# Low-rank weights made on ScalarE and GpSimd, and the first scratch rows requested ahead of four loads, in an eight-core recurrent block kernel

## The chip, the cores and the metric

The kernel runs as one program on the eight cores of one Trainium2 chip. The metric is device time of the slowest core in microseconds (us), the median of several runs; lower is better. The engines are called as in the profile: PE is TensorE, with PEld its weight loads, DVE is VectorE, ACT is ScalarE, POOL is GpSimd and SP is SyncE, whose queue issues most of the DMA transfers.

## The reference

Two layers, each of the form x + s * silu(g), on an input of 2 sequences of 2048 tokens of width 256. Cut to what matters here:

```python
# layer 0: s is a Mamba block and an MLP, g a gated MLP with 4-bit weights
xn = layernorm(x)
xc = silu(causal_conv4(xn1 @ in_proj) + conv_b)       # 512 channels
dt, Bm, Cm = split(xc @ x_proj); dt = softplus(dt @ dt_proj + b)
h = exp(dt * A) * h + dt * Bm * xc                     # 16 states a channel, over all tokens
y = sum(h * Cm) + D * xc;  s = (y * silu(z)) @ out_proj ...
g = silu(fp4_linear(silu(fp4_linear(xn, w_gate)) * fp4_linear(xn, w_up), w_down))
# fp4: blocks of 16 scaled by their largest entry / 6 and rounded to the 4-bit grid
# layer 1: s is attention; g is three pairs of linear layers with
w = (q / 7.5 - 1) * scale;  y = x @ w.T + bias + (x @ la.T) @ lb.T      # 6 of them, 256 x 256, rank 32
```

## The kernel before

Each core owns 256 tokens of both sequences. The recurrence of layer 0 needs the state that the tokens before them leave, so each core first computes that state over up to 1792 earlier tokens of each sequence ("the part before"), and then its own tokens in chunks of 128. What the tokens of a core have fewer of than 1792 is masked by `preal`.

**The part before.** It goes in 8 blocks of 448 tokens (4 for each sequence). For a block: statistics of its rows on VectorE (`stats`, L850, L853) from a load into one of two buffers `px`; ten tiny operations on GpSimd that turn statistics into scale and bias (`small`, L691), done for block 0, for blocks 1 and 2, and for blocks 3 to 7 in one go each; normalisation on ScalarE (`xhat`, L730); transposes on PE (L812); scale and bias on ScalarE (`u`, L740); a mask on GpSimd (`real`, L701); a convolution as 64 matmuls on PE (`conv`, L820; its weights are made once on GpSimd, `tap`, L709); SiLU (`xc`, L757) with a table load behind it; the projection (`xp`, L828, L881); the step sizes `dt` (L831) with a softplus made of twenty ScalarE activations (L767, L773, L777, L781, L785) and four sums on PE (`sum`, L840); a running sum and the product that drives the state (`later`, L897, and `w`, L902) on VectorE.

Then the block's 32 **steps**: 16 states n in 2 halves. A step takes one row of the projection, spread over the 128 partitions (`pbrow`), times the drive, on GpSimd (L718; for n = 1, 5, 9 and 13 PE spreads the row and VectorE multiplies, L654, L910); ScalarE makes the decays (L796, at most three ahead); VectorE multiplies and accumulates (L919). There are 8 buffers for the products and 3 for the rows. SyncE loads the rows from a scratch in DRAM. The work that prepares block k + 1 is put between the steps of block k by tables of places (`BEFORE_ACT` and so on: a name and the step ahead of which it stands, counted from the block's start).

**Ahead of the steps** stands a set-up, whose order is written out by hand for each engine: block 0's preparation, the 4-bit quantisation of `w_gate`, `w_up` and `w_down` (in `gate_raw` and `down_raw`: largest entries, division, rounding, and scaling back, L292 to L298 and L2150 to L2161 on VectorE, L1993 and L2000 on GpSimd), the turning of the quantised weights (in 14 pieces, transposed into PSUM on PE, L2091, and copied out by ScalarE, L2047; the semaphore `turn_out` counts them), and the six low-rank weights of layer 1: PE multiplies `la` by `lb` (`fold`, L2080), VectorE keeps the product (L2176), makes weights of the integers (L2169), scales them (L2171) and adds the product (L2183).

The buffers of the steps (`pwb`, `pbrow`, `pstate` and the second `pdrive` and `plater`) lie over those of the set-up (`gate_raw`, `down_raw`, `mark`, `small`, `lora_scale`, `lb_raw`), so a row can be loaded only when what lies there is used up: SyncE and the other engines wait for all 14 turned weights and all low-rank work (`LORA_DONE`) before the first step.

## Time and profile before

| | |
|---|---|
| median of 3 runs | 950.89 us (950.18 to 954.0) |
| the profiled execution | 959.75 us, its span 958.0 us (core 6, the slowest) |
| busy: PE, DVE, ACT, POOL | 691.1, 706.9, 606.0, 610.6 us |
| the part before, its steps | from 121 us |

The profile is of one execution. It gives each instruction with its start and length, and for idle time of an engine what ended it (the releaser). An engine's share of busy time is an average over the whole program; what one edit is worth is read where it stands.

### The profile page before, as it was taken

How to read it: one execution, taken by the hardware profiler on the slowest of the kernel's cores; microseconds unless marked ns; L12 is line 12 of the kernel's file. 1: busy time of each engine (PE TensorE's matmuls, PEld its weight loads, DVE VectorE, ACT ScalarE, POOL GpSimd, SP SyncE). 2: the span in 40 equal slices, each digit the busy share in tenths (PEclk: the TensorE clock that was granted, in tenths of full speed). 3: DMA queues.
4: the chain of work that ended last, by engine and by line, in shares of the span. 5: the costliest groups of instructions: out<-in, count | busy, mean ns of one | idle time of the engine just before them, and what ended most of it. 6: DMA issues, size and time to landing. Idle time of an engine off the chain costs nothing. (4 is left out here: it accounts for less than half of the span.)

```text
span 958.0 us, 9002 instructions; the slowest of 8 cores (937.0 to 958.0 us)
## 1 busy us (share of the span) xinstructions
PE 691.1 (72%) x2016; PEld 376.3 (39%) x2016; DVE 706.9 (74%) x1713; ACT 606.0 (63%) x1156; POOL 610.6 (64%) x396
## 2 busy tenths in 40 slices
PE   1888756997997988979779771440446787686885
PEld 1544322443443433424334220220334566465653
DVE  1889675868948859978779699577799988794132
ACT  1026058788768779897877797577556776373322
POOL 2583089798577667987778775939765855660110
PEclk9997967885886877969979886665679699798988
DMA  7601321516212012111111111110111111110000
GB/s 184 191 1 40 100 80 39 126 49 183 48 39 69 29 40 68 39 49 39 48 39 40 50 41 44 32 30 20 66 55 43 58 29 61 33 45 1 1 0 22
DMA packets 43142, 51.98 MB, mean 54 GB/s; under 512 B 10374, under 2 KB 37442, under 8 KB 42962
## 3 DMA queue, kind: packets, MB, share of 16 engines
q1 hardware_dynamic: 41602, 51.03, 18.9%
q10 hardware_dynamic: 1488, 0.40, 0.3%
q14 instruction: 36, 0.29, 0.1%
q8 instruction: 16, 0.26, 0.1%
HBM read 50.59 MB, written 0.82 MB: 54 GB/s over the span
## 5 line engine op out<-in xcount | busy, mean ns | idle before, releaser
L718 POOL TENSOR_TENSOR pwb<-pdrive,pbrow 128x896 f32<-128x896 f32 x192 | 395.1, 2093 | 142.9 <-DVE pwb L919 79.1
L796 ACT ACTIVATE y_ps<-plater,aneg 128x448 f32<-128x448 f32 x342 | 207.8, 624 | 104.9 <-DVE pwb L919 101.2
L919 DVE SCALAR_TENSOR_TENSOR pwb<-y_ps,pwb 128x448 f32<-128x448 f32 x342 | 204.0, 620 | 70.9 <-ACT y_ps L796 51.9
L820 PE MATMUL bank<-pu,pconv 128*128 128x448 f32 x384 | 163.1, 584 | 3.6 <-POOL pu L701 3.6
L919 DVE SCALAR_TENSOR_TENSOR pwb<-unit,pwb 128x448 f32<-128x448 f32 x170 | 105.6, 621 | 24.7 <-ACT unit L796 16.0
L796 ACT ACTIVATE unit<-plater,aneg 128x448 f32<-128x448 f32 x170 | 105.9, 623 | 24.2 <-DVE pwb L919 18.7
L820 PEld LDWEIGHTS bank<-pu,pconv 128*128 128x128 f32 x384 | 77.9, 205 | 86.9 <-issue 81.6
L1493 POOL TENSOR_TENSOR drive<-wx,rows 128x1024 f32<-128x1024 f32 x32 | 76.0, 2376 | 36.5 <-DVE unit L1687 29.1
L654 PE MATMUL unit<-pxp,ident 16*128 16x448 f32 x64 | 43.1, 762 | 65.5 <-DVE pwb L910 65.5
L1687 DVE TENSOR_TENSOR_SCAN unit<-unit,drive 128x512 f32<-128x512 f32 x64 | 76.3, 1220 | 12.7 <-ACT unit L1235 10.0
L910 DVE TENSOR_TENSOR pwb<-pdrive,unit 128x896 f32<-128x896 f32 x64 | 69.2, 1081 | 9.6 <-issue 9.6
L1235 ACT ACTIVATE unit<-dt,aneg 128x254 f32<-128x254 f32 x128 | 54.5, 465 | 0.8
L998 PE MATMUL y_ps<-ident,hc 128*128 128x128 f32 x256 | 40.1, 313 | 20.6 <-DVE hc L1695 20.6
L820 PE MATMUL unit<-pu,pconv 128*128 128x448 f32 x128 | 52.1, 562 | 0.0
L840 PE MATMUL bank<-psoft,ident 128*128 128x448 f32 x96 | 51.6, 623 | 0.0
L654 PEld LDWEIGHTS unit<-pxp,ident 16*128 16x128 f32 x64 | 11.9, 231 | 89.2 <-issue 87.2
L998 PEld LDWEIGHTS y_ps<-ident,hc 128*128 128x128 f32 x256 | 34.2, 162 | 28.2 <-DVE hc L1695 24.6
L1695 DVE TENSOR_TENSOR hc<-unit,rows 128x512 f32<-128x512 f32 x64 | 42.8, 683 | 0.8
L840 PE MATMUL bank<-pdrive,ident 128*128 128x448 f32 x48 | 29.1, 694 | 19.2 <-ACT psoft L781 18.5
L831 PE MATMUL bank<-pxp,w_dt 16*128 16x448 f32 x48 | 33.5, 836 | 10.8 <-DVE pxp L881 10.4
L1244 ACT ACTIVATE carry<-unit 128x4 f32<-128x4 f32 x64 | 10.1, 169 | 45.4 <-DVE unit L1703 45.3
L820 PEld LDWEIGHTS unit<-pu,pconv 128*128 128x128 f32 x128 | 25.3, 197 | 25.5 <-issue 25.5
(306 smaller groups left out, 1269.6 us busy)
## 6 DMA issues: line engine op xcount, KB each, us to landing
pbrow<-before_rows SPq DMA_DIRECT2D x96, 224.0 KB, 3.1
rows<-rows_scratch SPq DMA_DIRECT2D x32, 256.0 KB, 3.3
px<-in_before_dram SPq DMA_DIRECT2D x13, 448.0 KB
w_f<-in_L_attn_ffn_w_dram SPq DMA_DIRECT2D x2, 1024.0 KB
w_l<-in_L_ffn_qweights_dram SPq DMA_DIRECT2D x1, 1536.0 KB, 8.7
lora_scale<-in_L_ffn_scales_dram SPq DMA_DIRECT2D x2, 768.0 KB, 7.8
w_in<-in_L_attn_in_proj_w_dram SPq DMA_DIRECT2D x2, 512.0 KB, 9.6
psoft<-in_L_attn_conv_w_dram SPq DMA_DIRECT2D x1, 1024.0 KB, 18.6
```

Source lines behind the costliest of these rows:

```text
L654: nc.tensor.matmul(pwide[:, 0:BLK], ident[0:NS, n:n + 1].to_broadcast([NS, P]), pxp[k % 2][0:NS, :], start=True, stop=True).then_inc(b_pe, 1)
L718: nc.gpsimd.tensor_tensor(dst, w, row, ALU.mult).then_inc(b_wb_pool, 1)
L796: nc.scalar.activation(pdecay[q % NDEC][:, 0:BLK], plater[k % 2][:, g, 0:BLK], ACT.Exp, scale=aneg[:, g, n:n + 1]).then_inc(b_decay, 1)
L820: last = t.matmul(pbank[name, k][:, 0:BLK], pconv[:, j, tap, g * P:(g + 1) * P], pu[:, j, NTAP - 1 - tap:NTAP - 1 - tap + BLK], start=(j = ...
L840: last = t.matmul(pbank[f"dt{g}", k][:, 0:BLK], one[:, :], part, start=(n == 0), stop=(n == 3))
L910: v.tensor_tensor(*wb_operands(s), ALU.mult).then_inc(b_wb_dve, 1)
L919: v.scalar_tensor_tensor(pwb[s % NWB][:, j, :], pdecay[(2 * s + j) % NDEC][:, 0:BLK], 1.0, pwb[s % NWB][:, j, :], ALU.mult, ALU.mult, accu ...
L998: last = t.matmul(y_ps[j][:, g * P:(g + 1) * P], hc[n % NPROD][:, g * B + j, :], ident[:, :], start=False, stop=(n == NS - 1), is_transpos ...
L1235: last = a_.activation(u[:, k * TOK:(k + 1) * TOK].rearrange("p (b t) -> p b t", b=B)[:, :, 1:TC], dt[p][:, g, :].rearrange("p (b t) -> p ...
L1493: g_.tensor_tensor(drive[n % 2][:, :, :].rearrange("p (g b) t -> p g b t", b=B), wx[p][:, :, :].rearrange("p g (b t) -> p g b t", b=B), ro ...
L1687: v.tensor_tensor_scan(u[:, :], u[:, :], d, 0.0, ALU.mult, ALU.add).then_inc(S["scan_done"], 1)
L1695: v.tensor_tensor(hc[n % NPROD][:, 4 * half:4 * half + 4, :].rearrange("p (g b) t -> p g b t", b=B), unit_of(ch, n, half)[:, :].rearrange( ...
```

## The change

It does five things. (1) Of the low-rank work only the folds' matmuls stay where they were: ScalarE copies the folds out and makes weights of the integers, GpSimd scales and adds, with one operation for three weights each. (2) The scratch is laid out anew, so that the rows and `pstate` lie over the first `gate_raw` alone, the other buffers over the rest, and there are two `lora_scale`, both loaded at once; engines wait for what lies under the buffer they write. (3) The rows of block 0 are requested after four of the turned weights; the loads of blocks 4 to 7 for the statistics, which stood ahead of them, stand between the rows, and their statistics between the steps of block 0 (`DVE_ONCE`). (4) `small` for blocks 3 to 7 moves on GpSimd from ahead of step 14 to ahead of step 40 (block 1). (5) In the set-up PE transposes block 0 ahead of the folds and turns weights later, and other pieces change their order.

```diff
-POOL_ONCE = [(14, ("small", 2))]
+POOL_ONCE = [(40, ("small", 2))]
+DVE_ONCE = [(2, ("stats", 4)), (12, ("stats", 5)), (20, ("stats", 6)), (28, ("stats", 7))]
...
+        pstate = psb("pstate", [P, B, NBLK_B, DG, NS])
+        pbrow = [psb(f"pbrow{k}", [P, BLK]) for k in range(NBROW)]
+        pwb = [psb(f"pwb{k}", [P, 2, BLK]) for k in range(NWB)]
         pdrive.append(psb("pdrive1", [P, DG, BLK]))
         plater.append(psb("plater1", [P, DG, BLK + 1]))
-        pwb = [psb(f"pwb{k}", [P, 2, BLK]) for k in range(NWB)]
-        pbrow = [psb(f"pbrow{k}", [P, BLK]) for k in range(NBROW)]
-        pstate = psb("pstate", [P, B, NBLK_B, DG, NS])
...
-        lora_scale = psb("lora_scale", [P, NLIN // 2, KD, D])
-        lb_raw = psb("lb_raw", [LR, NLIN, D])
+        psb("between", [P, (NWB * 2 * BLK + NBROW * BLK + B * NBLK_B * DG * NS) - (3 * NGP * D + KD * IQ + 9 * P)])
+        lora_scale = [psb(f"lora_scale{k}", [P, NLIN // 2, KD, D]) for k in range(2)]
+        lb_raw = mark[0:LR, 0:NLIN * D].rearrange("p (i d) -> p i d", i=NLIN)
...
+        PX_AT = {(0, 4): 4, (0, 8): 5, (0, 11): 6, (0, 15): 7, (1, 6): NBLK, (1, 12): NBLK + 1,
+                 **{(k, 2): NBLK + k for k in range(2, NBLK - 3)}}
...
         def before_sp(sp, early):
             todo = list(early)
-            sp.wait_ge(turn_out, N_TURNS)
-            sp.wait_ge(lora_deq, LORA_DONE)
+            sp.wait_ge(turn_out, 2 * KD)
             for k in range(NBLK):
+                if k == 1:
+                    sp.wait_ge(w_out_done, out_of("add1"))
                 for n in range(NS):
-                    if n == 2 and k + 3 < NBLK:
-                        px_load(sp, NBLK + k)
+                    if (k, n) in PX_AT:
+                        px_load(sp, PX_AT[k, n])
...
             elif name[:3] == "exp":
...
+                if k == 1:
+                    act.wait_ge(w_out_done, out_of("lora1"))
...
@@ gpsimd, set-up
                 pool_tap(pool, 2)
+                pool_tap(pool, 3)
                 divide(0)
-                pool_tap(pool, 3)
                 pool_small(pool, 1)
                 divide(1)
                 unscale(0)
+                lora_scaled(0)
                 divide(2)
                 unscale(1)
+                lora_added(0)
                 pool_front(pool, "real", 1)
                 unscale(2)
+                lora_scaled(1)
+                lora_added(1)
...
@@ scalar, set-up
+                    if (name, k) == ("near", 0):
+                        for i in range(NLIN):
+                            keep_fold(i)
+                    if (name, k) == ("u", 1):
+                        dequant(0)
+                        dequant(1)
                     if (name, k) == ("dt0", 0):
-                        turns(0, 4)
                         act.wait_ge(small_in, 16 * (len(load_small) + len(load_gate) - 1))
+                    if (name, k) == ("ln1", 0):
+                        turns(0, 2)
+                    if (name, k) == ("ln2", 0):
+                        turns(2, 4)
...
@@ tensor, set-up
-                pe.wait_ge(first_in, 16 * len(load_first))
-                for i in range(NLIN):
-                    fold(i)
                 for name, k in SET_UP_PE:
-                    if name == "xp":
+                    if name == "conv0":
+                        pe.wait_ge(first_in, 16 * len(load_first))
+                        for i in range(NLIN):
+                            fold(i)
+                    if name == "sum0":
                         turns(0, 4)
-                    if name == "sum0":
-                        turns(4, 8)
-                    if name == "sum2":
-                        turns(8, N_TURNS)
                     pe_front(pe, name, k)
+                turns(4, N_TURNS)
...
@@ vector, set-up
-                for i in range(NLIN):
-                    keep_fold(i)
...
-                lora_half(0)
-                add_folds(0)
...
-                        dve_stats(dve, 4)
-                lora_half(1)
-                add_folds(1)
-                for n in range(5, NBLK):
-                    dve_stats(dve, n)
```

How the order of instructions moves is shown at three places; the rows are the program's, in order on one engine, with what an instruction waits for in brackets (`before_dve` is VectorE's count, `before_pe` PE's, `before_wb_pool` that of the products on GpSimd).

SyncE's queue before, from the load of block 3 (the first `px` rows) to the first rows of block 0 (`pbrow`):

```order
L595 DMA px<-in_before_dram 112x4x256 [waits before_pe]
...
L613 DMA before_rows<-pxp 16x448 [waits before_dve]
L1961 DMA lora_scale<-in_L_ffn_scales_dram 128x6x256 [waits lora_dequant]
L595 DMA px<-in_before_dram 112x4x256 [waits before_dve]
...
L642 DMA pbrow<-before_rows 128x448 [waits before_rows_out,lora_dequant,turn_out]
L595 DMA px<-in_before_dram 112x4x256 [waits before_dve]
...
L642 DMA pbrow<-before_rows 128x448 x2
```

The same stretch of SyncE's queue in the changed kernel:

```order
L599 DMA px<-in_before_dram 112x4x256 [waits before_pe]
...
L617 DMA before_rows<-pxp 16x448 [waits before_dve]
L647 DMA pbrow<-before_rows 128x448 [waits before_rows_out,turn_out]
L647 DMA pbrow<-before_rows 128x448 x2
L599 DMA px<-in_before_dram 112x4x256 [waits before_dve]
L599 DMA px<-in_before_dram 1x4x256
L647 DMA pbrow<-before_rows 128x448 [waits before_wb_pool] x3
L599 DMA px<-in_before_dram 112x4x256 [waits before_dve]
...
L647 DMA pbrow<-before_rows 128x448 [waits before_wb_pool] x2
```

The second load of scales and the four loads that wait for VectorE stood ahead of the first row; now three rows stand ahead of the first of those loads, and the others follow between the later rows.

ScalarE's set-up before, from the bias of block 0 (L740) to the first step-size activation (L767):

```order
L740 ACTIVATE pu<-bank,b1c,g1c 128x452
L747 ACTIVATE u_t<-pu 128x2 x3
L757 ACTIVATE pxc<-bank,cb 128x448
L730 ACTIVATE px<-px,psm 113x256 x2
...
L757 ACTIVATE pxc<-bank,cb 128x448
L760 ACT_TABLE_LOAD
L740 ACTIVATE pu<-unit,b1c,g1c 128x452
...
L2047 ACTIVATE w_g<-unit 128x352 x2
L2047 ACTIVATE w_g<-y_ps 128x352
L767 ACTIVATE psoft<-bank,dtb 128x448
```

The same stretch of ScalarE in the changed kernel:

```order
L745 ACTIVATE pu<-bank,b1c,g1c 128x452
L2088 ACTIVATE w_f<-unit 128x512
...
L752 ACTIVATE u_t<-pu 128x2 x3
L762 ACTIVATE pxc<-bank,cb 128x448 x2
...
L765 ACT_TABLE_LOAD
L735 ACTIVATE px<-px,psm 113x256 x4
L2095 ACTIVATE w_l<-w_l,mone 128x1536 x2
L745 ACTIVATE pu<-unit,b1c,g1c 128x452
L745 ACTIVATE pu<-bank,b1c,g1c 128x452
L772 ACTIVATE psoft<-bank,dtb 128x448
```

The copies of the folds and the two wide activations came in; the normalisations of block 1 went behind the table load, and the four copies of turned weights behind the first step-size activation.

GpSimd in the changed kernel, early in block 1 (`pdrive1` is block 1's drive, `pwb` the products, `psm` the small operations):

```order
L723 TENSOR_TENSOR pwb0<-pdrive1,pbrow0 128x896
L723 TENSOR_TENSOR pwb1<-pdrive1,pbrow0 128x896
L723 TENSOR_TENSOR pwb4<-pdrive1,pbrow1 128x896
L723 TENSOR_TENSOR pwb5<-pdrive1,pbrow1 128x896
L723 TENSOR_TENSOR pwb6<-pdrive1,pbrow2 128x896
L723 TENSOR_TENSOR pwb7<-pdrive1,pbrow2 128x896
L696 TENSOR_TENSOR psm<-pmv,epsc4 113x20
L696 TENSOR_TENSOR psm<-psm,mhalf4 113x20
```

Before, the ten small operations stood after the tenth product of block 0; now they stand after the sixth product of block 1, which is that of step 39.

## Rows read from the trace of the kernel before

**Rows 1.** Cores: span and mean granted clock, of the slowest core.

```profile
core 6: 958.0 us, clock 0.806
```

**Rows 2.** Timeline, 92 to 127 us: start, us, engine, line, operation, [idle before <-releaser].

```profile
92.97 23.95 SPq L595 DMA_DIRECT2D px<-in_before_dram  x8
117.05 0.36 SPq L642 DMA_DIRECT2D pbrow<-before_rows  x1
119.92 1.40 DVE L850 BATCH_NORM_STATS2 pst<-px 113x6 f32<-113x256 f32 x4 [3.98 <-DMA px<-in_before_dram]
120.98 4.11 POOL L718 TENSOR_TENSOR pwb<-pdrive,pbrow 128x896 f32<-128x896 f32 x2 [31.35 <-DMA pbrow<-before_rows]
...
123.15 0.62 DVE L919 SCALAR_TENSOR_TENSOR pwb<-y_ps,pwb 128x448 f32<-128x448 f32 x1 [1.40 <-issue]
```

**Rows 3.** Waits of SyncE's queue, 0 to 130 us: total, times, longest.

```profile
SPq L595 <- DVE pmv L853: 17.3, 3, 8.4
SPq L1961 <- DVE w_l L2171: 16.3, 1, 16.3
```

**Rows 4.** Timeline, 20 to 63 us, all engines.

```profile
20.57 2.04 PE L2080 MATMUL unit<-lb_raw,w_d 32*128 32x256 f32 x4 [20.57 <-DMA lb_raw<-in_L_ffn_lora_b_dram]
...
31.07 1.01 PE L812 MATMUL unit<-ident,px 113*128 113x113 f32 x4
...
34.30 2.09 POOL L701 TENSOR_TENSOR pu<-pu,preal 128x904 f32<-128x904 f32 x1 [9.78 <-ACT pu L740]
...
36.44 14.42 PE L820 MATMUL bank<-pu,pconv 128*128 128x448 f32 x32 [3.60 <-POOL pu L701]
...
59.72 3.17 PE L820 MATMUL bank<-pu,pconv 128*128 128x448 f32 x8
...
60.37 1.08 ACT L730 ACTIVATE px<-px,psm 113x256 f32<-113x256 f32 x2
```

**Rows 5.** Timeline, 63 to 100 us, PE and ScalarE.

```profile
63.58 1.28 ACT L760 ACT_TABLE_LOAD   x1
...
74.01 0.72 ACT L740 ACTIVATE pu<-bank,b1c,g1c 128x452 f32<-128x452 f32 x1
...
77.11 0.63 ACT L767 ACTIVATE psoft<-bank,dtb 128x448 f32<-128x448 f32 x1 [0.96 <-PE bank L831]
...
83.32 1.83 PE L840 MATMUL bank<-pdrive,ident 128*128 128x448 f32 x2 [0.68 <-DVE pdrive L887]
...
86.34 0.57 ACT L781 ACTIVATE psoft<-psoft 128x448 f32<-128x448 f32 x1
...
93.75 0.39 ACT L2047 ACTIVATE w_d<-unit 64x256 f32<-64x256 f32 x1
...
98.70 0.91 PE L840 MATMUL bank<-psoft,ident 128*128 128x448 f32 x2
```

**Rows 6.** By tile, 0 to 128 us: count, shortest, median and longest ns.

```profile
L2171 DVE TENSOR_TENSOR w_l<-w_l,lora_scale x2: 1759/1760/1760, 90.7 to 105.0; 128x1536 f32<-128x1536 f32 x2
...
L785 ACT ACTIVATE psoft<-psoft x4: 567/570/575, 79.7 to 85.9; 128x448 f32<-128x448 f32 x4
...
L2159 DVE TENSOR_TENSOR down_raw<-down_raw,mark x1: 1607/1607/1607, 83.7 to 83.7; 128x1408 f32<-128x1408 f32 x1
L2000 POOL TENSOR_TENSOR down_raw<-down_raw,small x1: 2587/2587/2587, 87.0 to 87.0; 128x1408 f32<-128x1408 f32 x1
...
L2150 DVE TENSOR_SCALAR mark<-gate_raw x2: 1240/2962/4683, 48.5 to 62.5; 88x2048 int32<-88x2048 int32 x2
```

**Rows 7.** Timeline, 140 to 210 us: the small operations, and block 1.

```profile
143.26 0.23 POOL L691 TENSOR_TENSOR psm<-pmv,epsc 113x20 f32<-113x20 f32 x1
...
152.84 8.20 POOL L718 TENSOR_TENSOR pwb<-pdrive,pbrow 128x896 f32<-128x896 f32 x4
...
154.94 0.62 DVE L919 SCALAR_TENSOR_TENSOR pwb<-y_ps,pwb 128x448 f32<-128x448 f32 x1 [2.81 <-POOL pwb L718]
...
203.34 0.58 ACT L730 ACTIVATE px<-px,psm 113x256 f32<-113x256 f32 x1
```

More of the change, by code:

```diff
@@ L543, in program @@
         SET_UP_DVE = [("stats", 0), ("stats", 1), ("stats", 2), ("xp", 0), *((f"relu{g}", 0) for g in ALL), ("stats", 3),
-                      ("negative", 0), ("later0", 0), ("w0", 0), ("later1", 0), ("w1", 0), ("stats", 4), ("later2", 0),
-                      ("w2", 0), ("later3", 0), ("w3", 0), ("stats", 5), ("stats", 6), ("stats", 7)]
+                      *((f"{what}{g}", 0) for g in ALL for what in ("later", "w"))]
         MARKS = {"stats": 2 * NTILE, "small": 10, **{f"later{g}": 2 for g in range(DG)}}
@@ L869, in dve_front @@
             b, r0 = batch_and_place(k)
+            if name == "stats":
+                return dve_stats(dve, k)
             if name == "low":
@@ L883, in dve_front @@
                 g = int(name[4])
+                if k == 1:
+                    dve.wait_ge(w_out_done, out_of("lora1"))
                 if k >= 2:
@@ L1924, in program, with out_of @@
         N_TURNS = len(gate_turns)
-        LORA_DONE = 4 + 2 * NLIN
-        folded = [w_f2[:, 2 * i:2 * i + 2, :].rearrange("p k d -> p (k d)") for i in range(4)]
-        folded += [w_f1[:, k, 0:2 * D] for k in range(KD)]
+        W_OUT = ("out0", "lora0", "out1", "add0", "out2", "lora1", "add1")
+        fold_of = [w_f2[:, :, :].rearrange("p k d -> p (k d)"), w_f1[:, :, :].rearrange("p k d -> p (k d)")]
+        def out_of(what):
+            return W_OUT.index(what) + 1
         weights = [(gate_raw[0][:, :, :].rearrange("p j (s b) -> p (j s) b", b=QB), GR, NGP * D // QB),
@@ L1973, in _ @@
                     scales_in(0)
+                    scales_in(1)
                     px_load(sp, 3)
                     rows_out(sp, 0)
-                    scales_in(1)
-                    for n in range(4, NBLK):
-                        px_load(sp, n)
                 early, rest = own_steps(SP_TAIL)
@@ L2054, in _, with keep_fold, dequant @@
                 act.wait_ge(c_done, 9)
-                for n, (name, k) in enumerate(SET_UP_ACT):
+                def keep_fold(i):
+                    act.wait_ge(turn_full, i + 1)
+                    nc.scalar.activation(fold_of[i // 3][:, (i % 3) * KD * D:(i % 3 + 1) * KD * D], turn_bank(i)[:, :], ACT.Copy)\
+                        .then_inc(lora_deq, 1)
+                def dequant(half):
+                    wl = w_l[:, NLIN // 2 * half:NLIN // 2 * (half + 1), :, :].rearrange("p i k o -> p (i k o)")
+                    act.wait_ge(lora_in, 16 * (len(load_lora) + 2))
+                    nc.scalar.activation(wl, wl.bitcast(I32), ACT.Identity, scale=1.0 / 7.5, bias=mone[:, 0:1])\
+                        .then_inc(lora_deq, 1)
+                for name, k in SET_UP_ACT:
+                    if name == "power":
+                        nc.scalar.activation(aneg[:, :, :], al_raw[:, :, :], ACT.Exp).then_inc(b_act, 1)
+                        continue
+                    if name == "negative":
+                        act.wait_ge(*marked("power", 0))
+                        nc.scalar.activation(aneg[:, :, :], aneg[:, :, :], ACT.Copy, scale=-1.0).then_inc(b_act, 1)
+                        continue
+                    if (name, k) == ("near", 0):
[4 more added lines that the diff above has]
+                        dequant(1)
                     if (name, k) == ("dt0", 0):
-                        turns(0, 4)
                         act.wait_ge(small_in, 16 * (len(load_small) + len(load_gate) - 1))
+                    if (name, k) == ("ln1", 0):
+                        turns(0, 2)
+                    if (name, k) == ("ln2", 0):
+                        turns(2, 4)
                     act_front(act, name, k)
-                nc.scalar.activation(aneg[:, :, :], al_raw[:, :, :], ACT.Exp).then_inc(b_act, 1)
                 turns(4, N_TURNS)
@@ L2087, in turns @@
                         dst, parts = gate_turns[n]
-                        pe.wait_ge(w_out_done, 1 + min(n // 4, 2))
+                        pe.wait_ge(w_out_done, out_of(f"out{min(n // 4, 2)}"))
                         turn_bank_free(pe, NLIN + n)
```

63 lines of the change are left out of this document (27 added, 36 removed).

## Prediction

> **What bounds the kernel now.** I read the spans of the cores first: the profiled execution took 959.75 us on core 6, 958.0 of it span [rows 1], so 1.75 us lie around the span. The median of the runs is 950.89, 8.9 below; differences are worked out in the profile's own time and taken off the median at the end. No engine is busy for more than about three quarters of the span, so waits decide, and I went through the timeline from the front.
>
> The set-up ends when GpSimd makes its first product of a row and the drive (L718). It starts at 120.98 after 31.35 us of idleness that a transfer ended, and VectorE's first accumulating step (L919) follows at 123.15 [rows 2]. The view of what SyncE's queue waited for tells why the row came late: the queue held four blocks' input loads, each waiting for VectorE's statistics of the block before in the same buffer (17.3 us in three waits), and ahead of them a second load of the low-rank scales that waited 16.3 us for VectorE to use up the first [rows 3]. Only then, at 117.05, was the first row requested [rows 2]. Nothing else was missing: the last turned weight was copied out at 94.14 (93.75 + 0.39) [rows 5] and the last matmul of the four step-size sums ended at 99.61 [rows 5].
>
> After 123 us the eight blocks run as a chain of ScalarE decays, GpSimd or VectorE products and VectorE accumulations; whatever starts that chain earlier is kept to the end of the program, as long as the chain is not stopped elsewhere.
>
> **The change: the start.** With the rows ahead of the loads the start is set by whichever of four things is last: the rows, the turned weights, the last sum, GpSimd's own queue. I walk each.
>
> PE did the six low-rank folds from 20.57, when the first loads landed, until 31.07, and then the transposes of block 0, the bias on ScalarE, the mask on GpSimd (34.30 to 36.39), and the convolution from 36.44 to 62.89 [rows 4]. Now the transposes stand ahead of the folds, so bias and mask run beside the 10.5 us of folds, and the convolution follows them at 31.1: 5.3 earlier. The copies of the folds are ScalarE's; they sit beside the folds, as VectorE's did, and ScalarE has nothing else there. With the same 26.45 us the convolution ends at 57.5.
>
> ScalarE then does the last SiLU (0.6, as 448 columns take [rows 6]), the table load (1.28), four normalisations of block 1 (two took 1.08, so 2.2) [rows 4, 5], and, new, the two integer-to-weight activations of 128x1536. The trace has none of that width; 128x448 took 0.57 [rows 6]. Below, one is at least 0.57; above, in proportion to the columns, 1.95. I take 1.95, an estimate, since the work is by column: 3.9 for two. Two bias activations of block 1 (1.4) [rows 5] follow, and the first step-size activation comes at 57.5 + 0.6 + 1.3 + 2.2 + 3.9 + 1.4 = 66.9; before it came at 77.11, held by the turns that stood ahead on PE and by VectorE. Its chain of twenty took 9.8 (77.11 to 86.91) [rows 5]; four copies of turned weights at 0.39 now stand in it, 1.6: it ends at 78.3.
>
> The four sums on PE took 83.32 to 99.61, with six turns between them whose last copy is the row at 93.75; I take 1.4 for those, so 14.9 net; the first pair of matmuls took 1.83, the last 0.91 [rows 5], and I keep that mixture. The first sum can begin when eight of the twenty activations are done, near 71, and the last ends near 86. Ten turned weights come after it now, at 0.39 a copy 3.9, and a hand-over: 91 for the last.
>
> GpSimd gets four products and additions of 128x1536. VectorE needed 1.76 for such a product; on the same 1408 columns GpSimd took 2.59 where VectorE took 1.61 [rows 6], so I estimate 1.76 x 1.61 = 2.83 each. Below, the 1408-column figure, 2.59; above, double, should VectorE be in its way. They begin when the first integer activation is done, near 63.6. The last quantised weight waits for VectorE's rounding, near 80, and behind it stand its scaling (2.6) and two of the new operations (5.7): GpSimd is free near 88, under the cover of the turns. Were that cover gone, each 1 us on these operations would cost 1. The rows wait only for the first four copies, in the middle of ScalarE's chain, and are there by 80.
>
> VectorE loses six copies, two conversions, two scalings and six additions. Nothing on the way to 91 needs that time except its roundings, which the forecast has ready about 4 us before the sums that wait for them.
>
> So the first product moves from 120.98 to 91: **minus 30**.
>
> **The change: the blocks.** Four statistics move into block 0 (1.8 each: four instructions of 1.40 together, and the aggregation) [rows 2]. The first fits where VectorE waits for GpSimd's first products, the second where it waits for ScalarE's pause with table loads and SiLU of block 1; the third and fourth stand in a stretch where VectorE has few gaps: plus 3.6. What the first row's late arrival cost between the first two pairs, under 2 us, I give to that same pause, which ends when PE has finished block 1's convolution either way.
>
> The ten small operations on the statistics of blocks 3 to 7 leave position 14 of GpSimd's block 0, where they took 143.26 to 152.84, 9.6 us, and VectorE then waited 2.81 and, in three smaller waits, about 2.1 for the next products [rows 7]: minus 4.9. They now stand ahead of step 40, in block 1, with the same 9.6. Behind them on GpSimd are the products of step 40 on. Waiting for them is ScalarE: its normalisation of block 3's rows stands ahead of step 39's decays, and behind it in its queue are those decays, which VectorE needs. GpSimd cannot be far ahead there: its second product of block 1 waits for the last drive of that block, after which VectorE has 18 accumulations and two products up to step 39, about 12 us, and GpSimd five products, 10.3 (two take 4.11 [rows 2]). So it starts the ten operations about when ScalarE wants their result; ScalarE waited for nothing at that point before (203.34) [rows 7]. Between no cost (GpSimd far ahead) and 9.6 I take 8.9 for the wait, less 1.2 that ScalarE lost soon after to an unfinished convolution and would not lose again, and half a microsecond of slack: **plus 7.2**.
>
> Sum: -30 + 3.6 - 4.9 + 7.2 = -24.1. From 959.75 that is 935.7; from the median, **927**.
>
> **The rivals.** A: the ten operations are hidden in block 1. GpSimd would have to reach step 40 a full 9.6 us before ScalarE's step 39. For it: VectorE now has statistics to do in block 0, so GpSimd gains on it. Against: the wait for block 1's last drive brings them together again. Then -31.3, 919.6.
>
> B: VectorE and GpSimd stand in each other's way while the low-rank weights are made. The masks of the quantised weights took 1.24 alone and 4.68 beside GpSimd [rows 6]. Four new operations, 11.3 us, lie beside that chain; if VectorE loses all of it, less its 4 us of slack, the start is 98 and the sum -17: 934. The Trainium skill, page "SBUF — State Buffer", section "Who interferes with whom", says that such pairs take an exclusive lock for a whole instruction; by that rule this rival holds whenever the instructions meet, and the two durations in the row are as it would have them.
>
> C, on the other side: the rows of block 0 get stuck behind the same loads, which now lie between them in SyncE's queue (before rows 4, 8, 11 and 15 of the block). Each load waits for statistics that VectorE makes at its steps 2, 12 and 20. The longest such wait was 8.4 [rows 3]; four of them, 33.6, would eat the 30, and with the 7.2 the kernel ends near 956, slower. It decides when VectorE reaches these steps later than GpSimd finishes the rows already loaded, three rows or 12 us on. By the order VectorE is within about 5 steps, so I doubt it.
>
> D: the start does not move, since some other wait (a load of small vectors for the second scaling, say, whose landing the trace does not show) holds the front: no change.
>
> **How the numbers follow.** Forecast 0.52 (its own range 921 to 933), A 0.20, B 0.18, C 0.05, D 0.05. The lower end is A with the start 6 us better, as it would be if activations and sums ran nearer their lower bounds: 913. The upper end is B with 7 us more: 941. Half a per cent, 4.8 us, is what a measurement of this kernel can tell from no change. Faster by more: forecast, A and B and a share of the others, 0.92; within: most of D, 0.04; slower: C, 0.04.
>
> **What would show it.** In the profile after: the first rows requested near 76 and the first product near 91; PE's convolution from about 31; two 128x1536 activations near 62 of under 2 us; the four new GpSimd operations under 3 us each, the last ending before the first product; in block 1 a ScalarE wait of about 9 us for GpSimd's small operations ahead of a normalisation. I am wrong if the first product stands after 100, if SyncE's row requests of block 0 wait for VectorE with GpSimd idle behind them, or if the small operations of block 1 end before ScalarE asks.

## The result, and the profile after

The kernel with the change took 939.16 us (median of four runs, 938.35 to 940.34), against 951.52 before in the same comparison: a ratio of 0.988, 95% interval 0.985 to 0.992. That is 12.4 us faster. The forecast was 927, 24 us faster; the direction was right, and half of the gain is missing. The ratios, here and below, leave out executions in which the cores of one die ran at a lower granted clock and took longer (two of the six of the run "... and later SiLU"), while the medians are of all executions.

The profiled execution took 938.35 us; its slowest core is core 4. The rows below are of core 6, which is the core of the rows of before, so that each can be set beside its forerunner. The first view is the timeline of the set-up (start, us, engine, line, operation, idle time before it and what ended it), and answers to [rows 2], [rows 4] and [rows 5].

```profile
23.16 2.07 PE L2138 MATMUL unit<-mark,w_d 32*128 32x256 f32 x4 [5.77 <-DMA mark<-in_L_ffn_lora_b_dram]
...
33.69 15.26 PE L827 MATMUL bank<-pu,pconv 128*128 128x448 f32 x32
...
64.95 3.03 ACT L2095 ACTIVATE w_l<-w_l,mone 128x1536 f32<-128x1536 int32 x2
...
69.11 0.62 ACT L772 ACTIVATE psoft<-bank,dtb 128x448 f32<-128x448 f32 x1
...
80.08 1.30 SPq L647 DMA_DIRECT2D pbrow<-before_rows  x3
...
91.43 0.91 PE L847 MATMUL bank<-psoft,ident 128*128 128x448 f32 x2
...
95.39 0.42 ACT L2077 ACTIVATE w_d<-unit 64x256 f32<-64x256 f32 x1
95.88 3.43 POOL L2027 TENSOR_TENSOR w_l<-w_l,w_f 128x1536 f32<-128x1536 f32 x1
106.32 28.66 POOL L723 TENSOR_TENSOR pwb<-pdrive,pbrow 128x896 f32<-128x896 f32 x14 [7.01 <-issue]
```

The rows are requested at 80.08, 37 us earlier than before, and the 31 us that GpSimd waited are gone. But the first product stands at 106.32 and not at 91. Its row says why it is as late as that: 7.01 us of idleness that "issue" ended, which means that GpSimd waited for nothing that the profile shows. Ahead of that gap stands the last new operation, which ended at 99.31; the last turned weight was there at 95.81. On every core it is the same picture, with the gap between 7.00 and 7.01.

The second view is the timeline of the same stretch, VectorE and GpSimd side by side.

```profile
66.59 3.67 POOL L2020 TENSOR_TENSOR w_l<-w_l,lora_scale 128x1536 f32<-128x1536 f32 x1 [4.74 <-ACT w_l L2095]
67.01 5.40 DVE L2217 TENSOR_TENSOR gate_raw<-gate_raw,mark 88x2048 f32<-88x2048 f32 x1
70.23 4.63 POOL L2003 TENSOR_TENSOR down_raw<-down_raw,small 128x1408 f32<-128x1408 f32 x1
...
74.83 3.67 POOL L2010 TENSOR_TENSOR gate_raw<-gate_raw,small 88x2048 f32<-88x2048 f32 x1
74.90 7.75 DVE L2206 TENSOR_SCALAR mark<-down_raw 128x1408 int32<-128x1408 int32 x1 [1.30 <-POOL down_raw L2003]
78.47 3.43 POOL L2027 TENSOR_TENSOR w_l<-w_l,w_f 128x1536 f32<-128x1536 f32 x1
...
86.09 0.99 PE L847 MATMUL bank<-pdrive,ident 128*128 128x448 f32 x2 [1.34 <-DVE pdrive L898]
```

The mask of the third weight (L2206) took 7.75 us: it began as GpSimd's scaling began, and ended at 82.65, 0.75 after GpSimd's next operation ended (81.90). The rounding that took 5.40 takes 2.29 alone (the same operation on the first weight, at 49.11 on this core). The Trainium skill, page "SBUF — State Buffer", section "Who interferes with whom", says that of two such instructions the later one is fully blocked until the other is through; the trace agrees, and here the mask stayed blocked over two of GpSimd's instructions. What follows on VectorE's queue, two inputs of the step-size sums, came late, and PE waited for them (the last row).

The third view is the timeline of block 1, which answers to [rows 7].

```profile
175.96 10.28 POOL L723 TENSOR_TENSOR pwb<-pdrive,pbrow 128x896 f32<-128x896 f32 x5 [9.47 <-DVE pdrive L913]
186.19 0.24 POOL L696 TENSOR_TENSOR psm<-pmv,epsc 113x20 f32<-113x20 f32 x1
186.50 3.54 POOL L696 TENSOR_TENSOR psm<-psm,mhalf 113x20 f32<-113x20 f32 x1
...
195.83 0.60 ACT L735 ACTIVATE px<-px,psm 113x256 f32<-113x256 f32 x1 [8.82 <-POOL psm L696]
...
197.05 0.62 DVE L930 SCALAR_TENSOR_TENSOR pwb<-y_ps,pwb 128x448 f32<-128x448 f32 x1 [9.14 <-ACT y_ps L803]
205.18 0.62 DVE L930 SCALAR_TENSOR_TENSOR pwb<-y_ps,pwb 128x448 f32<-128x448 f32 x1 [5.34 <-ACT y_ps L803]
```

This is the stall that was forecast: ScalarE waits 8.82 us for the small operations, VectorE 9.14 for ScalarE. It is a new loss of the change.

Core 0 had nearly the same granted clock in both executions (0.82 and 0.83 in the mean), so its steps give a clean account. They are the starts of VectorE's first accumulating operation at steps 0, 32 and 64, and of the last one of step 255: before 120.28, 190.57, 254.65 and 654.34, after 104.79, 175.64, 247.88 and 646.34. So the start gained 15.5, block 0 lost 0.6 (70.85 against 70.29), block 1 lost 8.2 (72.24 against 64.08), and the rest up to the last step gained 1.2; with 0.6 behind it the core's span fell by 8.6, from 939.7 to 931.1. The remaining 4 of the 12.4 do not show on this core. In the profile before, cores 6 and 7 were the slowest: both spent 72.7 us in block 2 and 67.7 or 67.8 in block 3, where core 0 spent 64.5 and 63.3. The busy times by stretch (PE, weight loads, VectorE, ScalarE, GpSimd, then the granted clock of PE, DMA share, GB/s) show what was different there: first core 6 before, and then core 6 after.

```profile
235.00:355.00 120.00, 112.48 (x242) 50.03 (x240) 89.06 (x255) 89.54 (x161) 81.21 (x41) 0.78 0.19 52
```

```profile
235.00:355.00 120.00, 103.02 (x254) 47.73 (x253) 100.47 (x284) 102.91 (x185) 96.94 (x48) 0.87 0.19 50
```

The granted clock, a mix of its two levels of 1.2 and 2.4 GHz, was 0.78 of full speed (core 7: 0.77) and PE busy for longer, where the other six cores had 0.86 to 0.88. After, all eight cores have 0.87 to 0.89 in this stretch. Whether the change has to do with it stays open.

### The profile page after: what moved, and what is told of

It is laid out like the page before. It is cut to its first block and busy times, and to the rows that moved or that the text cites. A ratio compares the mean times of both kernels' runs of the same rounds, so it can differ in the third digit from the quotient of the medians.

```text
span 936.6 us, 9006 instructions; the slowest of 8 cores (929.0 to 936.6 us)
## 1 busy us (share of the span) xinstructions
PE 678.7 (72%) x2016; PEld 376.5 (40%) x2016; DVE 695.1 (74%) x1696; ACT 612.9 (65%) x1165; POOL 623.9 (67%) x400
## 5 line engine op out<-in xcount | busy, mean ns | idle before, releaser
L827 PE MATMUL bank<-pu,pconv 128*128 128x448 f32 x384 | 152.4, 553 | 0.0
L827 PEld LDWEIGHTS bank<-pu,pconv 128*128 128x128 f32 x384 | 73.7, 194 | 77.2 <-issue 75.7
L659 PE MATMUL unit<-pxp,ident 16*128 16x448 f32 x64 | 41.2, 730 | 56.2 <-DVE pwb L921 55.5
L1009 PE MATMUL y_ps<-ident,hc 128*128 128x128 f32 x256 | 42.0, 326 | 15.4 <-DVE hc L1706 15.4
L827 PE MATMUL unit<-pu,pconv 128*128 128x448 f32 x128 | 49.4, 538 | 0.0
L847 PE MATMUL bank<-psoft,ident 128*128 128x448 f32 x96 | 48.5, 589 | 0.0
L1009 PEld LDWEIGHTS y_ps<-ident,hc 128*128 128x128 f32 x256 | 36.5, 168 | 23.5 <-DVE hc L1706 19.3
```

What stands on the lines that cost most here:

```text
L659: nc.tensor.matmul(pwide[:, 0:BLK], ident[0:NS, n:n + 1].to_broadcast([NS, P]), pxp[k % 2][0:NS, :], start=True, stop=True).then_inc(b_pe, 1)
L827: last = t.matmul(pbank[name, k][:, 0:BLK], pconv[:, j, tap, g * P:(g + 1) * P], pu[:, j, NTAP - 1 - tap:NTAP - 1 - tap + BLK], start=(j = ...
L847: last = t.matmul(pbank[f"dt{g}", k][:, 0:BLK], one[:, :], part, start=(n == 0), stop=(n == 3))
L1009: last = t.matmul(y_ps[j][:, g * P:(g + 1) * P], hc[n % NPROD][:, g * B + j, :], ident[:, :], start=False, stop=(n == NS - 1), is_transpos ...
```

## The experiments

The questions are where the 15 us went that the start lacks (GpSimd's idle 7, the meeting of VectorE and GpSimd, the turned weights), and whether the loss in block 1 is what it seems. All runs are summed up here; the times are means over the eight cores, each worked out from eight rows of the timeline as shown above, and the ratio is to the kernel before.

| kernel | GpSimd's last set-up operation ends | last turned weight | first product (earliest, latest core) | median us | ratio to before on the same chip, 95% interval |
|---|---|---|---|---|---|
| before | 88.7 | 92.9 | 120.1 (116.7, 124.2) | 950.89 | 1 |
| after | 98.1 | 95.4 | 105.1 (101.9, 109.7) | 939.16 | 0.988 (0.985 to 0.992) |
| increments early | 98.8 | 96.0 | 98.8 (96.8, 102.6) | 933.93 | 0.983 (0.980 to 0.986) |
| short operations | 83.8 | 91.2 | 94.0 (91.4, 98.3) | 930.47 | 0.979 (0.977 to 0.981) |
| small operations split | 98.5 | 95.8 | 105.5 (101.5, 109.8) | 933.38 | 0.982 (0.980 to 0.984) |
| parts 3 and 4 undone | 97.8 | 95.7 | 112.2 (107.7, 115.9) | 943.02 | 0.992 (0.990 to 0.994) |
| early and split | 99.0 | 96.1 | 98.9 (96.2, 100.7) | 926.69 | 0.973 (0.970 to 0.976) |
| ... and set-up split | 99.8 | 95.7 | 99.7 (97.2, 102.2) | 926.00 | 0.973 (0.970 to 0.975) |
| ... and late half | 92.7 | 95.6 | 95.7 (93.9, 98.3) | 927.25 | 0.975 (0.972 to 0.978) |
| ... and later SiLU | 93.6 | 96.7 | 96.7 (94.1, 99.1) | 934.43 | 0.978 (0.975 to 0.981) |
| short and early | 84.7 | 91.6 | 91.6 (88.9, 94.4) | 929.20 | 0.976 (0.974 to 0.979) |
| before, increments early | 90.2 | 94.7 | 121.8 (117.4, 125.0) | 953.55 | 0.999 (0.997 to 1.002) |

**Increments early.** Between GpSimd's last addition and its first product stands a loop that raises 127 semaphores of the later phase. The page counts no semaphore instruction as busy.

```diff
+                for name in PER:
+                    if PER[name]:
+                        pool.sem_inc(S[name], PER[name])
                 pool_small(pool, 0)
...
                 lora_added(1)
-                for name in PER:
-                    if PER[name]:
-                        pool.sem_inc(S[name], PER[name])
```

> GpSimd's semaphore increments for the later phase are moved from its place behind the last low-rank addition to ahead of its first small operations, where it waits for the first statistics (5.5 us idle in the trace). Theory S, the 7.00 us ahead of the first product are these increments: the gap falls under 0.5 us, the first product moves from 102.6 to 109.7 (over the cores) to 96 to 103, and the total falls by 6 to 7, to about 932. Rival W, the 7.00 us hide a wait for something else (the last turned weight, a row): the first product moves by under 2 us and the total stays within 1 of 938.7. Rival G, the start moves by 7 and a later pause gives it back: total down by 3 or less, with the pause of block 1 longer by 4 or more.

The timeline of GpSimd on core 6, at the start and at the end of the set-up:

```profile
1.68 0.29 POOL L2039 TENSOR_SCALAR_AFFINE_SELECT ident<-ident 128x128 f32<-128x128 f32 x1 [0.24 <-POOL b_two L2037]
12.02 0.20 POOL L696 TENSOR_TENSOR psm<-pmv,epsc 113x4 f32<-113x4 f32 x1 [10.05 <-issue]
...
93.83 3.44 POOL L2027 TENSOR_TENSOR w_l<-w_l,w_f 128x1536 f32<-128x1536 f32 x1
97.22 18.49 POOL L723 TENSOR_TENSOR pwb<-pdrive,pbrow 128x896 f32<-128x896 f32 x9
```

The gap has moved with the loop: 10.05 us of "issue" now stand ahead of the first small operation, and none ahead of the first product. Theory S holds. The first product comes 6.3 us earlier in the mean, and the ratio falls by 0.0055, 5.2 us.

**Short operations.** The four low-rank operations keep their waits and lose their columns; most low-rank weights are then neither scaled nor get their folds.

```diff
-                    nc.gpsimd.tensor_tensor(lora_half(half), lora_half(half),
-                                            lora_scale[half][:, :, :, :].rearrange("p i k o -> p (i k o)"), ALU.mult)\
+                    nc.gpsimd.tensor_tensor(lora_half(half)[:, 0:16], lora_half(half)[:, 0:16],
+                                            lora_scale[half][:, 0, 0, 0:16], ALU.mult)\
...
```

> The four low-rank operations on GpSimd work on 16 of their 1536 columns, so that most of the low-rank weights are neither scaled nor get their folds. All waits stay. Theory B, these operations hold the start, by their own time and by slowing VectorE beside them: VectorE's masks of the second and third weights fall from 4.7 and 6.8 us to 1.3 to 3, GpSimd's last set-up operation ends 7 to 14 us earlier, the 7.0 us gap stays, and the total falls by 7 or more, to 931 or less. Rival L, the loads and the turned weights hold the start: the last turned weight is copied out within 2 us of before (91.4 to 99.2) and the total falls by at most 4 (GpSimd stands 2 to 4 us behind that copy).

The timeline of VectorE and GpSimd on core 6:

```profile
71.96 3.72 DVE L2206 TENSOR_SCALAR mark<-down_raw 128x1408 int32<-128x1408 int32 x1
75.71 0.89 DVE L2208 TENSOR_SCALAR mark<-mark 128x1408 f32<-128x1408 f32 x1
...
84.79 0.22 POOL L2027 TENSOR_TENSOR w_l<-w_l,w_f 128x16 f32<-128x16 f32 x1
95.22 6.18 POOL L723 TENSOR_TENSOR pwb<-pdrive,pbrow 128x896 f32<-128x896 f32 x3 [10.21 <-issue]
```

The two masks of the third weight fall from 7.75 and 2.66 to 3.72 and 0.89 us, GpSimd is through 14.3 us earlier, and the last turned weight comes 4.2 us earlier. Of this, 1.2 is only that the folds began earlier in this execution (20.0 against 21.2 in the mean); the rest is mostly that the sums on PE, which waited 2.5 us for VectorE in the mean of the cores, no longer wait. So the operations cost both ways, by their own time and by what VectorE and PE wait, and theory B holds in that; but the start gained 11 and not 14. The gap grew from 7.0 to 10.21: the increments run on beside an operation that is under way, and the 3.43 us of the last addition had hidden 3.2 of their ten.

**Short and early.** Both edits together.

> The four low-rank operations on 16 of their 1536 columns (most of the low-rank weights are neither scaled nor get their folds) and the increments ahead. Theory, with both gone the last turned weight is what holds the start: the first product follows it within 1 us, at 89 to 96, where the short operations alone left it at 91.4 to 98.3, and the forecast start of 91 is reached on the cores whose loads land early; total 2 to 3 below the 930.5 of the short operations alone. Rival, GpSimd's queue alone held the start: first product near 82 to 89, right behind its last operation, total 7 or more below.

```profile
84.22 0.22 POOL L2027 TENSOR_TENSOR w_l<-w_l,w_f 128x16 f32<-128x16 f32 x1
...
91.01 0.41 ACT L2077 ACTIVATE w_d<-unit 64x256 f32<-64x256 f32 x1
91.50 10.28 POOL L723 TENSOR_TENSOR pwb<-pdrive,pbrow 128x896 f32<-128x896 f32 x5 [7.06 <-ACT w_d L2077]
```

In this timeline (core 6 again) GpSimd waits 7.06 us for ScalarE's copy of the last turned weight, and starts within 0.1 us of its end. This is the start that was forecast, at 91.6 in the mean; it needed both of the overlooked costs to be gone. Against the short operations alone the first product comes 2.4 us earlier. The ratio falls by 0.0026, 2.5 us as expected, but the intervals overlap, so the times alone do not show it.

**Small operations split.** The small operations of block 3 alone (four columns) stand where GpSimd waits for block 1's last drive, the others (sixteen) a block later.

```diff
-POOL_ONCE = [(40, ("small", 2))]
+POOL_ONCE = [(33, ("small", 2)), (65, ("small", 3))]
...
-        SMALL_OF = (0, 1, 3, NBLK)
+        SMALL_OF = (0, 1, 3, 4, NBLK)
```

> The ten small operations for blocks 3 to 7 are split: those of block 3 alone ahead of step 33, where GpSimd waits 9.5 us for the last drive of block 1, and those of blocks 4 to 7 ahead of step 65. Theory, the stall of block 1 is ScalarE's wait for these operations and nothing else: that wait (8.8 us) goes, block 1 takes 64 to 65 us in place of 72.2, and the total falls by 7 to 8, to about 931. Rival, the stall only hides another (the unfinished convolution behind it, or the products of step 33 and after): a pause for the table loads or for GpSimd grows in its place and the total falls by 3 or less.

The timeline of block 1 on core 6:

```profile
166.70 0.21 POOL L696 TENSOR_TENSOR psm<-pmv,epsc 113x4 f32<-113x4 f32 x1
166.99 1.02 POOL L696 TENSOR_TENSOR psm<-psm,mhalf 113x4 f32<-113x4 f32 x1
...
176.22 26.62 POOL L723 TENSOR_TENSOR pwb<-pdrive,pbrow 128x896 f32<-128x896 f32 x13 [5.17 <-DVE pdrive L913]
...
188.43 0.62 DVE L930 SCALAR_TENSOR_TENSOR pwb<-y_ps,pwb 128x448 f32<-128x448 f32 x1 [0.25 <-ACT y_ps L803]
...
196.56 0.62 DVE L930 SCALAR_TENSOR_TENSOR pwb<-y_ps,pwb 128x448 f32<-128x448 f32 x1 [5.35 <-ACT y_ps L803]
```

The ten operations lie in GpSimd's wait, which is 5.17 in place of 9.47. VectorE's wait of 9.14 is 0.25, and the pause behind it (5.35) did not grow. Block 1 takes 64.2 us on core 0, 8.0 less; the ratio falls by 0.0065, 6.2 us, though the start was 0.4 later in this execution.

**Parts 3 and 4 undone.** The loads and statistics of four blocks and the small operations stand where they stood before; the low-rank work stays on ScalarE and GpSimd.

```diff
-POOL_ONCE = [(40, ("small", 2))]
-DVE_ONCE = [(2, ("stats", 4)), (12, ("stats", 5)), (20, ("stats", 6)), (28, ("stats", 7))]
+POOL_ONCE = [(14, ("small", 2))]
+DVE_ONCE = []
...
                     rows_out(sp, 0)
+                    for n in range(4, NBLK):
+                        px_load(sp, n)
```

> Only the move of the low-rank work to ScalarE and GpSimd, the layout and the set-up order stay; the loads for four statistics stand ahead of the rows again, their statistics in the set-up, and the ten small operations ahead of step 14 of block 0. Theory, the rows are what the other parts need: the first row is requested when the loads ahead of it are through, near 112, the first product comes near 115, block 1 has no stall (minus 8), block 0 pays for the small operations again (plus 5) less the two statistics (3.6): a total of about 943 to 946. Rival, VectorE without the low-rank work lets the loads through so early that the rows no longer hold the start: first product near 105, total 935 or less, and sending the rows ahead is worth nothing.

The timeline of SyncE and GpSimd on core 6:

```profile
87.19 18.48 SPq L599 DMA_DIRECT2D px<-in_before_dram  x8
105.79 0.36 SPq L647 DMA_DIRECT2D pbrow<-before_rows  x1
...
109.83 4.11 POOL L723 TENSOR_TENSOR pwb<-pdrive,pbrow 128x896 f32<-128x896 f32 x2 [14.79 <-DVE pst L857]
```

The rows again hold the start, 7.1 us behind the changed kernel's in the mean: the first is requested at 105.79, earlier than the 112 I expected, but in the order that the theory gives. The view names VectorE's statistics as what ended the wait, here and on six other cores, and the row on one (core 4). I read it as the row's on all, since the product starts 3.8 to 4.1 us after the request on each core, as it did in [rows 2] (3.9). The 943.02 lies at the lower end of the forecast. The low-rank work moved, with the layout and the order of the set-up, is worth 0.76%. The rows in front and the later small operations add 0.40%, 3.8 us, net of the loss in block 1; the two intervals just overlap. It is less than the 7.1 us of the start, and in this run the increments lay under a wait of 14 us again.

**Early and split.** The two edits that cost nothing, together.

> The increments ahead (as in the run with them early) and the small operations split (as in the run with them split), together. Theory, the two losses are apart, 6.3 us at the start and 8.0 in block 1 by the traces: first products at 97 to 103, block 1 in 64 to 65 us, total 924 to 929. Rival, a kernel that starts earlier meets a pause that the old start hid (block 1's convolution, or a late row): total 931 or more, with a new wait of over 3 us in block 0 or 1.

The gains add up: a ratio of 0.973, 926.69 us. First products stand between 96.2 and 100.7, and block 1 takes 64.2 us on cores 0 and 4. This version is faster than both kernels.

**... and set-up split.** On top of it, the eight-column small operations of blocks 1 and 2 are parted.

```diff
-        SMALL_OF = (0, 1, 3, 4, NBLK)
+        SMALL_OF = (0, 1, 2, 3, 4, NBLK)
...
                 divide(2)
+                pool_small(pool, 2)
                 unscale(1)
```

> As the last, and the eight-column small operations of blocks 1 and 2 in the set-up (10 us on GpSimd, behind the third statistics) are split too: block 1's ahead of the second weight's division, block 2's where GpSimd waits for the second weight's rounding. Theory, GpSimd's order and its meetings with VectorE hold the start: the second division ends some 8 us earlier, VectorE's 4.1 us wait for it goes, and the first product comes 3 to 6 us earlier, near 94; total 920 to 925. Rival, the front is held by the convolution and ScalarE's chain behind it, which this leaves alone: first product within 1.5 us of the last run, total 924 to 929.

The theory fell. The second division did end early (49.02 on core 6, against 58.22 in the changed kernel), and VectorE's 4.1 us wait went. In its place VectorE waits for the convolution's result, and GpSimd for ScalarE's integers, which stand behind the convolution (core 6):

```profile
63.95 0.61 DVE L890 TENSOR_TENSOR pxp<-bank,preal 48x448 f32<-48x448 f32 x1 [2.01 <-PE bank L835]
...
66.37 3.67 POOL L2020 TENSOR_TENSOR w_l<-w_l,lora_scale 128x1536 f32<-128x1536 f32 x1 [7.86 <-ACT w_l L2096]
...
74.67 0.89 DVE L2207 TENSOR_SCALAR mark<-down_raw 128x1408 int32<-128x1408 int32 x1 [1.29 <-POOL down_raw L2003]
...
93.91 0.44 PE L2150 MATMUL y_ps<-ident,down_raw 128*128 128x128 f32 x2 [3.10 <-POOL down_raw L2010]
```

So GpSimd idles first and does the same work at the same time as before. The last two rows show more. The third weight's mask, 7.75 us in the changed kernel, takes 0.89 on every core, since only GpSimd's short operations stand beside it now, and the sums on PE no longer wait for VectorE: the last ends at 88.6 in the mean, against 92.6 in the run before. Yet the last turned weight stays at 95.7 (96.1 before), because on every core PE now waits 2.3 to 4.0 us for GpSimd's scaling of the third weight. VectorE's lost time and GpSimd's longer queue thus each hold the turned weights at about the same time, and taking away the first alone gives nothing.

**... and late half.** On top of that, the second half's two operations stand ahead of step 20 of block 0 (`POOL_ONCE` gets `(20, ("lora", 0))`, and the two calls leave the set-up).

> As the last, and the second half's scaling and addition (3.45 and 3.43 us) leave the set-up for the place ahead of step 20 of block 0, where GpSimd waits 2.8 us for VectorE and then 4.4 us for a row. Theory, GpSimd's queue is last by 2 to 4 us at the start: the first product then follows the last turned weight within 1 us and comes 2 to 3 us earlier, the two operations are hidden in block 0, total 2 to 3 below the last run. Rival, the two operations cost in block 0 what the start gains, as the ten small operations did there: total within 1 us of the last run, with a VectorE wait for GpSimd of 2 us or more near step 20.

The first product now follows the last turned weight within 0.1 us and comes 4.0 us earlier than in the run before it, and yet the total does not move. The two operations themselves are hidden: behind them VectorE waits 0.31 us for GpSimd. Where the gain goes, PE shows. Here is PE, VectorE and the two operations on core 4 in this run, and then PE and VectorE on core 4 of the run "early and split":

```profile
93.88 28.68 POOL L727 TENSOR_TENSOR pwb<-pdrive,pbrow 128x896 f32<-128x896 f32 x14 [2.86 <-ACT w_d L2081]
122.49 3.45 POOL L2024 TENSOR_TENSOR w_l<-w_l,lora_scale 128x1536 f32<-128x1536 f32 x1
...
95.70 7.64 PE L831 MATMUL bank<-pu,pconv 128*128 128x448 f32 x16
...
111.01 13.42 PE L831 MATMUL bank<-pu,pconv 128*128 128x448 f32 x32
...
127.65 0.62 DVE L934 SCALAR_TENSOR_TENSOR pwb<-y_ps,pwb 128x448 f32<-128x448 f32 x1 [9.62 <-ACT y_ps L807]
```

```profile
98.25 6.28 PE L827 MATMUL bank<-pu,pconv 128*128 128x448 f32 x16
...
112.65 13.94 PE L827 MATMUL bank<-pu,pconv 128*128 128x448 f32 x32
...
129.80 0.62 DVE L930 SCALAR_TENSOR_TENSOR pwb<-y_ps,pwb 128x448 f32<-128x448 f32 x1 [5.00 <-ACT y_ps L803]
```

The convolution of block 1 begins only behind the last turned weight and lasts 28 us; it ends at 124.4 in the one and at 126.6 in the other. ScalarE's SiLUs wait for it, and VectorE for ScalarE. VectorE's first step, 6.8 us earlier on this core (96.05 against 102.83), meets a pause that is 4.6 longer. Over the eight cores the convolution begins at 97.2 in the mean in the one and 97.1 in the other, and the table load behind the last SiLU of block 1 stands at 125.5 and 124.8. VectorE's step 0 comes 3.2 us earlier in the mean, and its step 32 comes 0.8 later: the gain is gone by the end of block 0. By these traces the next bound is here.

**... and later SiLU.** To test this, block 1's SiLUs and what hangs on them stand two places later.

```diff
+            elif k == 1 and 0 <= place < 8:
+                later = 12
             elif k == 1 and place >= 8:
```

> As the run with the late low-rank half, and block 1's SiLU activations, its x_proj matmul and its masked copy two places later on their engines (place 14 in place of 12). Theory, an earlier start meets the convolution of block 1, which PE begins behind the last turned weight and ends near 124 whatever the start was: with two more steps ahead of the SiLU, VectorE's pause there (2.7 to 9.6 us) shrinks by about 4, and the total falls by 2 to 4, to 923 to 925, unless the chain behind it (18 places to the last drive) is short by as much. Rival, the chain of block 1 is already tight: the pause moves to the start of block 1 and the total stays within 1.5.

The theory fell, and the rival holds in part. VectorE's timeline on core 4 has the pause shorter (7.91 against 9.62), and a second one behind it, still in block 0 and not at the start of block 1:

```profile
132.51 0.62 DVE L936 SCALAR_TENSOR_TENSOR pwb<-y_ps,pwb 128x448 f32<-128x448 f32 x1 [7.91 <-ACT y_ps L809]
...
142.77 0.62 DVE L936 SCALAR_TENSOR_TENSOR pwb<-y_ps,pwb 128x448 f32<-128x448 f32 x1 [2.88 <-ACT y_ps L809]
```

The ratio is 0.978 against 0.975, some 3.5 us, and the intervals overlap: no gain, and whether it is a loss stays open. That another placing of block 1's chain would use the earlier start is not shown.

**Before, increments early.** The same move of the loop in the kernel before.

> The kernel before, with GpSimd's increments moved ahead of its first small operations and nothing else. Theory, the increments lay under the 31 us wait for the first row there: first product within 1 us of 117 plus 4 as before (the row is requested when SyncE's loads are through), total within 3 of the kernel before. Rival, they also cost in the kernel before: total 5 or more below.

No difference: 0.999 (0.997 to 1.002). The first product comes 1.7 us later in the mean, and so does the last turned weight (1.8). The 10 us were spent in the kernel before as well, under a wait of 31 us.

## Why the prediction was wrong

**The step that failed** is the start: "GpSimd is free near 88, under the cover of the turns", and with it the term of minus 30. Core 6 was forecast to make its first product at 91 and made it at 106.3, which is 15.3 late; in the mean of the cores the start moved by 15.0 (120.1 to 105.1). On core 6 the 15.3 are three pieces.

- **7.0: the increments.** I took GpSimd's queue as the operations that the profile lists, and costed the instructions between them at nothing. In [rows 2] they lay under the 31.35 us of waiting. With the wait gone they are the last thing ahead of the first product. Moving them gave 6.3 back at the start.
- **3.5: GpSimd behind the turns** (99.31 against 95.81). The new operations took 3.43 to 3.67 us on core 6, and up to 5.31 on others, where 2.83 was estimated; and GpSimd waited 5.20 us for VectorE's last rounding, which ended at 89.72 and not near 80.
- **4.8: the turns themselves** (95.81 against 91). The folds began at 23.16 in place of 20.57, since their loads landed later: 2.6. From there the forecast holds for a while (conv from 33.69 where 33.7 follows, first step-size activation at 69.11 where 69.5 follows). From the first fold to the last turned weight the forecast gives 70.4 us (20.57 to 91); core 6 took 72.7, and 70.8 in both runs with the short operations. So about 1.8 of the piece is the new operations' doing; 1.34 of it shows as PE's wait for VectorE. That only 0.4 is left is partly luck: the first sum began 2.8 late even so (76.44 where 73.6 follows), as four turned weights stand ahead of it on PE, 2.4 us that the forecast put at nothing, and the ten behind the sums took 3.5 where it had 5.

The second piece and the 1.8 of the third belong to rival B, the contention of VectorE and GpSimd, which I priced at 7 us at the start and gave 0.18. Its price was about right: with the increments out of the way in both, the operations' columns cost 7.2 us at the start in the mean (98.8 against 91.6), 4.4 of them at the last turned weight (96.0 against 91.6) and 2.8 in GpSimd's queue behind it. Its mechanism is only half of it. B booked all of the price to VectorE's lost time; the run with the set-up split shows that with the third mask back at 0.89 us the last turned weight stays, held by GpSimd's own queue. B's forecast of 934 lacked the increments.

**What held.** The rows were requested at 80 and waited for the products. The loads between them made GpSimd wait once for a row in block 0 (4.4 us on core 0), and VectorE did not wait for that, so rival C did not come. The convolution started right behind the folds. The two integer activations took 3.03 us together, under 2 each (3.9 was the estimate). The loss in block 1 was forecast as plus 7.2 with a ScalarE wait of about 9 us; it measured 8.2 (core 0) with a wait of 8.82 (core 6). Rival A fell with that, but the run with the small operations split shows that it is only a matter of which columns stand where.

**A smaller term that was off.** Block 0 was forecast to gain 1.3 in sum (plus 3.6, minus 4.9) and lost 0.6 on core 0. VectorE's four waits for products behind the small operations, 5.4 us there, went as forecast. So the four statistics and all else in the block cost 6.0 and not 3.6; in it, VectorE's pause behind block 1's convolution grew by 1.9 (from 3.98 to 5.92).

**The sum with the measured terms**, on core 0: minus 15.5, plus 0.6, plus 8.2, and minus 1.8 that the forecast did not have, gives minus 8.6 (by the unrounded numbers). The median moved by 12.4; what the slowest cores gained beyond that stays open, as said above. The run "early and split", which takes back the increments and the loss of block 1, is at 926.69: the forecast number, but not by the forecast's way.

## What to carry to other kernels

A wait hides whatever its engine does between its last work and the waiting instruction, and a profile that does not count semaphore instructions as busy shows nothing of it: before a wait is costed as gone, list from the program everything that the engine issues in between. When work moves from one engine to another, price it also by what it does to the instructions beside it on the engine that lost it; here four operations held up a mask that does not belong to them, and the sums behind it. When one of two delays is taken away and nothing moves, look whether the other ends at the same time. And before an early start is booked to the end, look for the next engine whose work does not begin earlier with it: here PE's convolution of the next block.

## What the runs showed of the hardware

- An increment of a semaphore as an instruction of its own cost GpSimd 0.079 us: 127 in 10.05 us, and 10.03 to 10.06 on every core of the seven runs that have them early. They go on beside an operation that is under way on GpSimd: behind a last addition of 3.43 us only 7.00 were left, behind one of 0.22 us 10.21.
- GpSimd's power (the operation with `mhalf`) goes by columns: 1.02 us for 4, 2.91 for 16 and 3.54 for 20, while the plain small operations take 0.20 to 0.24 at these widths. So the ten operations on four columns took 4.4 us (166.70 to 171.05), which fitted into GpSimd's wait in block 1.
- A VectorE mask of 128x1408 that took 0.89 us with only short GpSimd operations beside it (set-up split) took 7.75 beside two GpSimd operations in a row (3.67 and 3.43), and 3.72 beside one of them (3.68, short operations).
